# A three-stage decoder block: small operations of VectorE and ScalarE in other places of the order, and a decoding by halves

**Profiler page.** The page is one execution under the profiler, slowest core; times in us unless marked ns, Lnnn a source line. Parts: engine busy times, 40 slices in busy tenths (PEclk is TensorE's granted clock), DMA queues, the critical chain, the costliest instruction groups (busy, mean ns, idle before and its releaser), DMA issues. The chain is left out here.

```text
span 4091.1 us, 81919 instructions
## 1 busy us (share of the span) xinstructions
PE 3814.9 (93%) x25920; PEld 3393.8 (83%) x25920; DVE 2825.7 (69%) x5986; ACT 2746.4 (67%) x7632; POOL 2020.0 (49%) x2048
## 2 busy tenths in 40 slices
PE   5999999999999968999999999999869999999998
PEld 4878888887888757888888888888759998999997
DVE  4777877787788766777777777777645555555555
ACT  4777777777777754555555555555557777777776
POOL 5566556655665533555555555555423333333332
PEclk9999999999999989999999999999879999999999
DMA  3544454445445524454454454454421111111111
GB/s 105 112 110 92 100 120 103 92 105 120 98 92 111 119 77 133 111 127 124 110 137 118 110 138 110 114 134 110 103 80 50 50 50 51 54 50 54 57 50 45
DMA packets 146101, 391.60 MB, mean 96 GB/s; under 512 B 20084, under 2 KB 24820, under 8 KB 144244
## 3 DMA queue, kind: packets, MB, share of 16 engines
q1 hardware_dynamic: 146052, 390.99, 38.1%
HBM read 139.25 MB, written 50.86 MB: 46 GB/s over the span
## 5 line engine op out<-in xcount | busy, mean ns | idle before, releaser
L1671 ACT ACTIVATE e_diff<-e_diff,e_dcol 128x256 f32<-128x256 f32 x1024 | 508.5, 500 | 159.5 <-DVE e_diff L1721 158.9
L1721 DVE TENSOR_TENSOR e_diff<-e_recon_bank,e_xT 128x512 f32<-128x512 f32 x512 | 329.3, 685 | 381.4 <-PE e_recon_bank L1859 375.2
L1033 ACT ACTIVATE r_sT_hi<-r_scores 128x384 fp32r<-128x384 f32 x512 | 252.2, 493 | 448.9 <-DVE r_scores L1142 446.4
L1629 POOL TENSOR_TENSOR e_h_lo<-e_h,e_h_hi 128x256 fp32r<-128x256 f32 x256 | 201.6, 788 | 557.3 <-ACT e_h L1664 557.3
L378 ACT ACTIVATE a_prob<-a_scores,a_nmax 128x256 f32<-128x256 f32 x512 | 244.5, 478 | 305.4 <-DVE a_nmax L465 301.1
L1151 DVE TENSOR_TENSOR r_sT_lo<-r_scores,r_sT_hi 128x384 fp32r<-128x384 f32 x512 | 281.9, 551 | 163.2 <-ACT r_sT_hi L1033 163.1
L314 POOL TENSOR_TENSOR a_rstd<-a_var,a_power 128x16 f32<-128x16 f32 x128 | 386.9, 3023 | 10.0
L45 PE MATMUL a_proj<-a_w_hi,a_xt_hi 128*128 128x512 f32 x768 | 323.6, 421 | 67.0 <-DVE a_w_lo L565 32.4
L479 DVE TENSOR_TENSOR a_pT_lo<-a_probT,a_pT_hi 128x384 fp32r<-128x384 f32 x512 | 282.0, 551 | 79.6 <-ACT a_pT_hi L385 79.6
L1142 DVE TENSOR_TENSOR r_scores<-r_scores,r_mtab 128x256 f32<-128x256 f32 x512 | 218.1, 426 | 163.0 <-PE r_scores L1309 162.9
L46 PE MATMUL a_proj<-a_w_lo,a_xt_hi 128*128 128x512 f32 x768 | 305.3, 398 | 0.0
(11 more groups left out here) (251 smaller groups left out, 14140.8 us busy)
## 6 DMA issues: line engine op xcount, KB each, us to landing
a_stack<-a_qkT SPq DMA_DIRECT2D x384, 256.0 KB, 5.1
r_stack<-r_qkT SPq DMA_DIRECT2D x384, 256.0 KB, 4.3
r_xbuf<-x SPq DMA_DIRECT2D x65, 512.0 KB, 6.9
a_xt_raw<-xT SPq DMA_DIRECT2D x33, 512.0 KB, 7.6
r_ct_raw<-ctxT SPq DMA_DIRECT2D x33, 512.0 KB, 4.7
a_xtok<-x SPq DMA_DIRECT2D x32, 512.0 KB, 8.2
x<-a_x_sb SPq DMA_DIRECT2D x32, 512.0 KB, 5.9
x<-r_xbuf SPq DMA_DIRECT2D x32, 512.0 KB, 3.0
```

What stands on the lines that cost most here:

```text
L1033: act.activation(sT_hi[:, k], SB[k][:, 0:3 * P], ACT.Copy).then_inc(s_shi, 1)
L1671: last = act.activation(diff[:, k, c * T:(c + 1) * T], diff[:, k, c * T:(c + 1) * T], ACT.Square, bias=dcol[:, at:at + 1], accum_out=sq[:, ...
L1721: dve.tensor_tensor(diff[:, k], RB[k][:], xT[:, par, 2 * k:2 * k + 2].rearrange("p c t -> p (c t)"), ALU.subtract).then_inc(s_diff, 1)
```

**Timings so far.**

| | before |
|---|---|
| median of 3 runs | 4099.85 us (4096.94 to 4102.41) |
| profiled execution | 4092.94 us, span 4091.1 us |
| TensorE matmul busy | 3814.9 us (93%) |
| VectorE busy | 2825.7 us (69%) |
| ScalarE busy | 2746.4 us (67%) |
| GpSimd busy | 2020.0 us (49%) |
| TensorE's granted clock | 0.98 |

**Reference program.**

```python
# self-attention
k = _ln((x @ Wk.T).reshape(b, t, h, s), kln_w, kln_b)
q = _ln((x @ Wq.T).reshape(b, t, h, s), qln_w, qln_b)
v = (x @ Wv.T).reshape(b, t, h, s)
dot = jnp.where(causal, -jnp.inf, jnp.einsum('bqhs,bkhs->bhqk', q, k) * scalefactor)
attn = jax.nn.softmax(dot, axis=-1)
out = jnp.einsum('bhqk,bkhs->bqhs', attn, v).reshape(b, t, e)
x = _layernorm(x + out @ Wu.T)
...
# experts
h = jax.nn.relu(jnp.einsum('btd,ndh->nbth', x, W_enc) + b_enc[:, None, None, :])
recon = jnp.einsum('nbth,nhd->nbtd', h, W_dec) + b_dec[:, None, None, :]
losses = jnp.mean((recon - x[None]) ** 2, axis=(2, 3))
adp = connected_idx[jnp.argmin(losses, axis=0)]
mid = jax.nn.relu(jnp.einsum('btd,bdr->btr', x, W_down[adp]) + b_down[adp][:, None, :])
x = _layernorm(x + base + jnp.einsum('btr,brd->btd', mid, W_up[adp]) + b_up[adp][:, None, :])
```

**Change tried.** In the self-attention VectorE takes reciprocals and their widening in slot 0 instead of slot 1. ScalarE takes the affine of a slot between the raw copy and the square, and ahead of the value's copy. In the experts VectorE takes both statistics ahead of the difference of slot 7 instead of behind it, and TensorE decodes one half of the features, with all three products, and then the other.

```diff
--- before.py
+++ after.py
@@ -357,6 +357,9 @@
                 n = 2 * hj + par
                 act.wait_ge(s_proj, 4 * n + g + 1)
                 act.activation(qkn[:, g], PB[g % 2][:], ACT.Copy).then_inc(s_raw, 1)
+
+            def square(hj, par, g):
+                n = 2 * hj + par
                 act.wait_ge(s_raw, 4 * n + g + 1)
                 act.activation(PB[g % 2][:], PB[g % 2][:], ACT.Square, scale=float(S) ** -0.5).then_inc(s_sq, 1)
 
@@ -407,10 +410,12 @@
                         n = after(hj, par)
                         if s in QK_SLOTS:
                             raw(*n, QK_SLOTS.index(s))
+                        if s in TURN_SLOTS:
+                            affine(*n, TURN_SLOTS.index(s))
+                        if s in QK_SLOTS:
+                            square(*n, QK_SLOTS.index(s))
                         if s in V_SLOTS:
                             value_hi(*n, V_SLOTS.index(s))
-                        if s in TURN_SLOTS:
-                            affine(*n, TURN_SLOTS.index(s))
 
             for k in range(4):
                 if k in (WQ, WK):
@@ -420,6 +425,7 @@
                 act.activation(w_hi[:, k].rearrange("p c d -> p (c d)"), w_raw[k % 2], ACT.Copy).then_inc(s_whi, 1)
             for g in range(4):
                 raw(0, 0, g)
+                square(0, 0, g)
             act.wait_ge(s_cols, 2)
             for g in range(4):
                 affine(0, 0, g)
@@ -526,7 +532,7 @@
                         row_max(16 * (2 * hj + par) + s, s % 4)
                     if (prev or s >= 3) and (here or s < 3):
                         prob_lo(earlier(hj, par, s, 3)[0], (s - 3) % 2)
-                    if prev and s == 1:
+                    if prev and s == 0:
                         reciprocals(*before(hj, par))
                         widen(*before(hj, par))
                     if proj and s - 1 in QK_SLOTS:
@@ -1779,6 +1785,9 @@
             def step(hj, par, prev, here, proj):
                 i = 2 * hj + par
                 for s in range(N):
+                    if prev and s == 7:
+                        statistics(*before(hj, par), 0)
+                        statistics(*before(hj, par), 1)
                     if (prev or s >= 1) and (here or s < 1):
                         differ(N * i + s - 1, par if s else 1 - par, prev or s >= 2)
                     if prev:
@@ -1790,8 +1799,6 @@
                         if s == 4:
                             adapter_lo(*b)
                         if s == 7:
-                            statistics(*b, 0)
-                            statistics(*b, 1)
                             finish(*b, 0)
                             finish(*b, 1)
 
@@ -1846,19 +1853,20 @@
             def decode(e, n, guard):
 
                 hi, lo = h_hi[:, n % 2], h_lo[:, n % 2]
-                quarters = [(k, c, RB[k][:, c * T:(c + 1) * T], slice((2 * k + c) * P, (2 * k + c + 1) * P))
-                            for k in range(2) for c in range(2)]
-                pe.wait_ge(s_hhi, e + 1)
-                for k, c, out, ds in quarters:
-                    if guard and c == 0:
+                for k in range(2):
+                    if k == 0:
+                        pe.wait_ge(s_hhi, e + 1)
+                    if guard:
                         pe.wait_ge(s_diff, 2 * e - 1 + k)
-                    pe.matmul(out, dec_hi[:, n, ds], hi, start=c == 0, stop=False, skip_group_check=True)
-                    pe.matmul(out, dec_lo[:, n, ds], hi, start=False, stop=False, skip_group_check=True)
-                pe.wait_ge(s_hlo, e + 1)
-                for k, c, out, ds in quarters:
-                    last = pe.matmul(out, dec_hi[:, n, ds], lo, start=False, stop=c == 1, skip_group_check=True)
-                    if c == 1:
-                        last.then_inc(s_dec, 1)
+                    halves = [(RB[k][:, c * T:(c + 1) * T], slice((2 * k + c) * P, (2 * k + c + 1) * P)) for c in range(2)]
+                    for c, (out, ds) in enumerate(halves):
+                        pe.matmul(out, dec_hi[:, n, ds], hi, start=c == 0, stop=False, skip_group_check=True)
+                        pe.matmul(out, dec_lo[:, n, ds], hi, start=False, stop=False, skip_group_check=True)
+                    if k == 0:
+                        pe.wait_ge(s_hlo, e + 1)
+                    for c, (out, ds) in enumerate(halves):
+                        last = pe.matmul(out, dec_hi[:, n, ds], lo, start=False, stop=c == 1, skip_group_check=True)
+                    last.then_inc(s_dec, 1)
 
             def loss_sums(hj, par):
                 m = 2 * hj + par
```

**Predicted.** TensorE was taken to bound the kernel, busy 93% of the span, with only its waits to win. Terms 25 + 6 + 21 + 30 = 82 us, less about 10 for new waits, gave 4028 us, range 4005 to 4060.

**After the run.** New time over old: 0.9836, so faster.

The kernel after takes 4031.61 us (median of 4 runs, 4030.78 to 4036.18) against 4100.0 us before in the same comparison: ratio 0.9836, 95% interval 0.9819 to 0.9853, by the ratio about 67 us less. The profiled execution took 4030.88 us, span 4029.1 us.

A forecast was written before the change was run, and what follows sets the result against it.

The forecast's parts named there:

- the reciprocals and their widening in slot zero: Self-attention, VectorE: fills idle time there, the variance comes 1.03 us earlier; 25 us plus 6 us won.
- the experts' statistics ahead of the last difference: Experts, VectorE: they fit into 3.16 us of idle time; 30 of the 34.7 us wait behind the difference go.
- ScalarE's order: Self-attention: the affine one instruction earlier clears most of TensorE's 26.4 us wait behind it, say 21 us.
- the decoding by halves: Experts, TensorE: frees each bank earlier and costs nothing unless the hidden low part is late by 0.5 us.
- TensorE sets the pace: Whole kernel: TensorE is busy 93% of the span, so the change can only give back its waits.
- the wait behind the variance: Self-attention: reciprocals in slot zero bring the variance 1.03 us earlier, which clears TensorE's 25.0 us wait.
- a shorter wait for the normalised output: Self-attention: TensorE arrives about 0.8 us earlier, the result 1.0 us; about 0.2 of 0.9 us go, 6 in all.
- GpSimd's power: Experts: with the statistics earlier, GpSimd's power runs beside VectorE's differences; part of the 30 us term.
- The 10 us taken off for waits that appear behind those removed: Whole kernel: about 10 us deducted from the 82 us sum for new waits, giving 4028 us.

**Why the prediction was right in its total, and where its steps missed.**

**The outcome.** The forecast was 4028 us, in a range of 4005 to 4060, and the kernel took 4031.61. Two moves on VectorE make nearly all of it: the reciprocals and their widening in slot zero, alone, took the kernel from 4094.44 to 4061.28 us, and the experts' statistics ahead of the last difference, alone, from 4094.44 to 4066.27 us. Together that is 61 us of the 67 measured (interval 60 to 74). ScalarE's order alone gave nothing (4094.25 us), and the decoding by halves gave 12 us alone but, beside the statistics, only about 3: the experts took 1047.1 us before, 1022.0 with the statistics alone and 1019.0 with the whole change. No run has the two moves on VectorE together without the rest, so that they add up is read from these single runs.

**What bounds the kernel: right for the whole, too simple for the self-attention.** The forecast said that TensorE sets the pace and that only its waits can be won. TensorE's busy time stayed (3814.9 and 3812.1 us), and the span fell by 62 us. But in slots six to twelve of a batch's 16 a chain of VectorE's row maxima and ScalarE's exponents has a pace of its own: the exponent of slot twelve starts 17.75 or 17.76 us after that of slot six in the kernel before, in the kernel after and with ScalarE's order alone, though TensorE's product in slot ten comes 0.49 us earlier in the last two. The reciprocals shortened this chain itself: from the exponent of slot one to that of slot two it took 2.90 us before and 1.87 us with that move alone.

**The reciprocals: the total right, the split wrong.** The forecast gave 25 us for the wait behind the variance and 6 us for a shorter wait for the normalised output right behind it. The move alone made the self-attention 31.3 us shorter, but all of it at the first of these two waits: the slot that turns the reciprocals fell from 5.33 to 4.29 us, times 31 batches 32 us, and the wait for the output stayed (27.5 before, 27.2 us with the move alone). The step that failed took TensorE's idle time as the price of the wait. In the kernel before:

```profile
610.65 0.40 PE L47 MATMUL a_proj<-a_w_hi,a_xt_lo 128*128 128x512 f32 x1
611.86 0.66 PE L638 MATMUL a_proj<-a_idf,a_x_sb 128*128 128x128 f32 x4 [0.82 <-DVE a_var L454]
```

The row says 0.82 us, but it counts from the end of the row before, which is 0.40 us long, while these matmuls follow each other every 0.23 us. With the move alone the turning did begin 0.23 us after the matmul before; here that is 610.88, and it began at 611.86, so the wait cost 0.98 us. TensorE so arrived 1.0 us earlier at the next wait, as much as VectorE's result did, and that wait could not shrink.

**ScalarE's order: wrong.** The forecast gave 21 us, nearly the whole 26.4 us that TensorE spent waiting for the affine. Alone, the order gave 0 (ratio 1.0001, 0.9991 to 1.0011). It did what it was meant to do where it acts: slot eight fell from 4.71 to 4.25 us. But slot eleven rose by 0.40 us and slot fifteen by 0.1. The failed step took that wait as a delay of its own. It is two waits a batch, 0.21 us in slot eight and 0.67 us in slot ten, and only the first was won: TensorE came 0.40 us earlier to the second and the affine 0.49 us, so 0.60 us of it stayed. What was won in slot eight went in the slots behind, since the order does not shorten the chain that TensorE runs ahead of there: VectorE's row maximum, ScalarE's exponent behind it (idle for 1.57 us until it), the copy of the low rows and the next affine, which starts 14.32 us after the exponent of slot six in either order. Putting VectorE's first residual, on which TensorE then waited, one instruction earlier in the kernel after shortened slot eleven again to 1.44 us, and slot twelve grew from 3.81 to 4.07 us: 4030.05 us against 4031.61, no gain beyond the noise. That the wait moves is shown; which of VectorE's operations in slots seven to nine has to go for it to end was not tried.

**The statistics: right, with one wrong reason.** The forecast for the experts' statistics ahead of the last difference was 30 us, 28 were measured. It was right that the statistics fit into VectorE's idle time (3.16 us). It said that GpSimd's power, which makes the scale of the layer norm, would then run beside the differences; it did not, since GpSimd has to make the low part of the hidden layer first, and VectorE waits 1.16 us for the power with this move alone. The gain comes all the same, since VectorE does only the two outputs (1.53 us) and no statistics between one difference and the next: TensorE's time to the next decoding fell from 4.11 to 3.15 us.

**The halves: named as a risk, and it came.** The forecast called the decoding by halves free unless the low part of the hidden layer is late by 0.5 us. In decoding one it is: the low product is asked for four matmuls earlier, the weight load waits for GpSimd there, and the median gap from this decoding to the next grew from 5.85 to 6.29 us (in the kernel after the weight load waits for it 31 times). This takes back what the halves save elsewhere; the median step is 32.06 us with the statistics alone and 32.08 with both. The 3 us that the experts still are shorter lie in single batches: of 31 steps eleven take 32.4 us or more with the statistics alone and one with both; why is open.

**The 10 us taken off for waits that appear behind those removed** had the right direction and half of the size. The forecast's terms add up to 82 us, and the moves gave 33, 0 and 28 one by one, 61 together. The 21 us between are ScalarE's 21, the 6 for the normalised output and 2 of the statistics, less 8 that the reciprocals gave beyond their 25. That the total came within 4 us is in part luck: two of its terms came to nothing, and a deduction made for no place in particular covered half of them.

The Trainium skill (Perfetto Trace Analysis, "Optimization Strategies") says that where the matmul engine idles for other engines, those that block the critical path are to be improved. The runs agree for the reciprocals, which stood in the way on VectorE (33 us). ScalarE was named as the end of 26.4 us of waits, and making it earlier won nothing (ratio 1.0001), since it was itself held by VectorE further back.

**What to carry to other kernels.**

Of a tuned kernel's waits, ask first how much earlier the releasing engine can be at the *next* place too: work moved into a real idle gap (1.03 us into 1.13) of an engine on which all that follows depends paid in full, while a swap of two neighbours on an engine that itself waits for a third one only moved the wait. Time each slot of the bounding engine before and after, since a list of waits can fall by 8 us with nothing won. When a product is cut in halves, look when its last operand is now asked for.

**What the runs showed of the hardware that was not expected.**

The idle time printed in front of a matmul is less than what the wait costs, since it counts from the end of the row before, and these rows overlap (0.40 us long, 0.23 us apart). The affine's wait in slot eight was 0.21 us by the row, and the slot fell by 0.46 us when it went; the variance's was 0.82 us, and the slot fell by 1.05. The weight load's rows come nearer: they have 0.45 us for the first, and for the second 1.26 us, of which 0.27 stay in the kernel after. Over the kernel before they are, for the affine and for the experts' difference:

```profile
PEld a_proj L45 <- ACT a_qkn L367: 40.7, 60, 0.9
PEld e_recon_bank L1855 <- DVE e_diff L1721: 38.8, 30, 1.4
```

The matmuls' own rows for the same waits are 26.4 and 34.7 us. Some waits stand in the weight load's rows alone: with the first residual moved one instruction earlier in the kernel after, the list for the matmuls has the same 30 waits for the affine (17.7 us), that for the weight loads 60 (32.1 us), and the second 30, of 0.24 us in slot twelve, stand where most of the gain went back.
